# Order of averages in the norms of an eight-layer kernel, and where two scan layers make their constants

### What does this kernel compute?

```python
x: (8, 256, 16, 16)                       # float32, 2048 tokens of 256 channels
def _ln_c(v, eps=1e-06):                  # over channels
    m = jnp.mean(v, axis=1, keepdims=True)
    s = jnp.var(v, axis=1, keepdims=True)
    return (v - m) / jnp.sqrt(s + eps)
# _ln_t(t, eps=1e-05): the same over the channels of the tokens
x = x + L0_conv(_ln_c(x));  t = t + L0_ffn(_ln_t(t))    # layers 0, 1
x = x + L1_conv(_ln_c(x));  t = t + L1_ffn(_ln_t(t))    # layers 2, 3
x = x + L2_conv(_ln_c(x));  t = t + L2_ffn(_ln_t(t))    # layers 4, 5
x = x + L3_conv(_ln_c(x));  t = t + L3_ffn(_ln_t(t))    # layers 6, 7

# layer 2: constants of the scan order, from a (heads, 4) weight
s = jnp.sqrt(jnp.clip(jnp.abs(a * d - b * c), 0.001))
a, b, c, d = (a / s, b / s, c / s, d / s)
score = jnp.real(w) + 1.3 * jnp.imag(w);  perm = jnp.argsort(score)
# layer 3: constants of the buckets
scores = jnp.einsum('bnd,kd->bnk', _l2norm(x), _l2norm(means))
cluster_prompts = means @ prompt_weight.T
A = -jnp.exp(A_logs)                      # both
```

### Which lines change?

TensorE's order in all norms becomes four averages of X, then four averages of squares. In layer 2 the determinants are made between centring and scaling and the scores behind the scaling; ScalarE makes the root and the decay constants behind its part of the norm. In layer 3 the rows of means are scaled between centring and scaling, TensorE turns them behind its part of the norm, and VectorE copies the result behind the scaling; TensorE and ScalarE wait for that copy behind their parts of the norm.

```diff
     def norm_tensor(self, pe, layer, last=True):
-        for u in range(UNITS + 1):
-            if u < UNITS:
-                pe.wait_ge(self.summed, self.norm_nth(layer, u))
-                self.nc.tensor.matmul(self.bank(u), self.mean_m, self.XN[:, 1, u * UNIT:(u + 1) * UNIT], start=True, stop=True).then_inc(self.mean_ready, 1)
-            if u >= 1:
-                pe.wait_ge(self.squares_summed, self.norm_nth(layer, u - 1))
-                self.nc.tensor.matmul(self.bank(UNITS + u - 1), self.mean_m, self.SQ[(u - 1) % 2][:, 0, :], start=True, stop=True).then_inc(self.var_ready, 1)
+        for u in range(UNITS):
+            pe.wait_ge(self.summed, self.norm_nth(layer, u))
+            self.nc.tensor.matmul(self.bank(u), self.mean_m, self.XN[:, 1, u * UNIT:(u + 1) * UNIT], start=True, stop=True).then_inc(self.mean_ready, 1)
+        for u in range(UNITS):
+            pe.wait_ge(self.squares_summed, self.norm_nth(layer, u))
+            self.nc.tensor.matmul(self.bank(UNITS + u), self.mean_m, self.SQ[u % 2][:, 0, :], start=True, stop=True).then_inc(self.var_ready, 1)
 
 # layer 2, VectorE
+    def find_determinants(dve):
+        # the six operations on det, the last with then_inc(vector_step.sem, 1)
     def vector(dve):
         dve.wait_ge(k.unit_done, k.order[layer] * UNITS)
-        # the six operations on det
-        k.norm_vector(dve, layer, find_scores)
+        k.norm_vector(dve, layer, find_determinants)
+        find_scores(dve)
         dve.wait_ge(neg_a_ready.sem, neg_a_ready(1))
         V.tensor_scalar(neg_a, neg_a, -1.0, None, ALU.mult)
 # layer 2, ScalarE
     def scalar(act):
+        k.norm_scalar(act, layer, k.eps6, last=False)
+        A(neg_a, k.a_log1, ACT.Exp).then_inc(neg_a_ready.sem, 1)
         act.wait_ge(vector_step.sem, vector_step(DET))
         A(det[1], det[0], ACT.Sqrt).then_inc(root_ready.sem, 1)
-        A(neg_a, k.a_log1, ACT.Exp).then_inc(neg_a_ready.sem, 1)
-        k.norm_scalar(act, layer, k.eps6)
 # layer 3, TensorE
     def tensor(pe):
+        k.norm_tensor(pe, layer, last=False)
         pe.wait_ge(vector_step.sem, vector_step(2))
         # transposes of mean_rows into bank(0), products of means and prompt weights into bank(1)
         mm.then_inc(tensor_step.sem, 1)
         pe.wait_ge(prep_ready.sem, prep_ready(1))
-        k.norm_tensor(pe, layer, last=False)
         turn_tokens(pe, 0)
 # layer 3, VectorE
+    def find_mean_rows(dve):
+        V = nc.vector
+        dve.wait_ge(root_ready.sem, root_ready(1))
+        V.tensor_scalar(norm[:, 1:2], norm[:, 1:2], 1e-12, None, ALU.max)
+        dve.drain()
+        V.reciprocal(norm[:, 0:1], norm[:, 1:2])
+        dve.drain()
+        V.tensor_scalar(mean_rows, k.means, norm[:, 0:1], None, ALU.mult).then_inc(vector_step.sem, 1)
+        dve.wait_ge(neg_a_ready.sem, neg_a_ready(1))
+        V.tensor_scalar(neg_a, neg_a, -1.0, None, ALU.mult)
     def vector(dve):
         # mean_sq, its sum, columns, diag_d, memsets of table and prompts: as before
-        # the body of find_mean_rows
+        k.norm_vector(dve, layer, find_mean_rows)
         dve.wait_ge(tensor_step.sem, tensor_step(1))
         V.tensor_copy(columns[:, :, 0:buckets], bank(0)[:, 0:CT * buckets].rearrange("p (t n) -> p t n", n=buckets))
         V.tensor_copy(prompts[:, 64 + states:64 + 2 * states], bank(1)[0:buckets, 0:states])
         dve.drain().then_inc(prep_ready.sem, 2)
-        k.norm_vector(dve, layer)
 # layer 3, ScalarE
         A(neg_a, k.a_log2, ACT.Exp).then_inc(neg_a_ready.sem, 1)
+        k.norm_scalar(act, layer, k.eps5, last=False)
         act.wait_ge(prep_ready.sem, prep_ready(2))
-        k.norm_scalar(act, layer, k.eps5, last=False)
         copy_tokens(act, 0)
```

More of the change, by code:

```diff
@@ L1511, in tensor @@
         k.unit_end(pe, layer, UNITS - 1)
+    def find_determinants(dve):
+        V = nc.vector
+        mob = k.mob.rearrange("p (a h) -> p a h", h=heads)
+        V.tensor_tensor(det[0], mob[:, 0], mob[:, 3], ALU.mult)
+        V.tensor_tensor(det[1], mob[:, 1], mob[:, 2], ALU.mult)
+        dve.drain()
+        V.tensor_tensor(det[0], det[0], det[1], ALU.subtract)
+        dve.drain()
+        V.tensor_scalar(det[1], det[0], -1.0, None, ALU.mult)
+        dve.drain()
+        V.tensor_tensor(det[0], det[0], det[1], ALU.max)
+        dve.drain()
+        V.tensor_scalar(det[0], det[0], 0.001, None, ALU.max).then_inc(vector_step.sem, 1)
     def find_scores(dve):
@@ L1706, in vector @@
         V = nc.vector
-        mob = k.mob.rearrange("p (a h) -> p a h", h=heads)
         dve.wait_ge(k.unit_done, k.order[layer] * UNITS)
[L1709 to L1718, removed]
-        k.norm_vector(dve, layer, find_scores)
+        k.norm_vector(dve, layer, find_determinants)
+        find_scores(dve)
         dve.wait_ge(neg_a_ready.sem, neg_a_ready(1))
```

### What does the profiler show before the change?

The page is one execution under the profiler, slowest core; times in us unless marked ns, Lnnn a source line. Parts: engine busy times, 40 slices in busy tenths (PEclk is TensorE's granted clock), DMA queues, the critical chain, the costliest instruction groups (busy, mean ns, idle before and its releaser), DMA issues.

```text
span 1967.3 us, 22984 instructions
## 1 busy us (share of the span) xinstructions
PE 1460.1 (74%) x7296; PEld 1096.7 (56%) x7297; DVE 1016.4 (52%) x1730; ACT 594.9 (30%) x1147; POOL 341.9 (17%) x390
## 2 busy tenths in 40 slices
PE   3877565999995688756677765489639995785884
PEld 1444465999994355524333432379638992454872
DVE  4333334222224644635999999456463435546442
ACT  2333321333233354334434342311221112131222
POOL 0000002222220100000000000057404540003770
PEclk8978657999996779976887887789869996886997
DMA  8000060111102000032333332612442212201334
GB/s 306 1 0 0 0 214 25 36 37 38 35 30 96 0 0 0 1 128 78 107 107 108 107 108 75 214 64 91 139 171 67 69 64 94 59 32 54 101 100 136
DMA packets 91635, 152.22 MB, mean 77 GB/s; under 512 B 22893, under 2 KB 70702, under 8 KB 90414
## 3 DMA queue, kind: packets, MB, share of 16 engines
q1 hardware_dynamic: 74254, 107.66, 16.5%
q0 software_dynamic: 15744, 43.01, 6.7%
q10 hardware_dynamic: 1568, 0.71, 0.1%
HBM read 116.45 MB, written 34.90 MB: 77 GB/s over the span
## 4 chain that ended last, share of the span: by engine, by line
PE 52%; DVE 21%; DVEq 7%; ACT 6%; DMA 4%; issue 4%; POOL 3%; SPq 1%; ACTq 1%; POOLq 0%
PE PS L876 16%; PE PS L891 12%; DVE W L2163 7%; DVEq L2161 4%; PE PS L484 3%; PE PS L1326 2%; PE PS L525 2%; PE PS L863 2%; DMA W<-rows_y 1%; DVE W L2157 1%; POOL rows_y L794 1%; PE PS L212 1%; POOL S L790 1%; DMA S<-rows_x,SOURCE 1%; PE PS L889 1%
## 5 line engine op out<-in xcount | busy, mean ns | idle before, releaser
L790 POOL DMA_INDIRECT S<-rows_x,SOURCE x164 | 171.2, 1044 | 1199.2 <-DVE SOURCE L1054 1137.4
L876 PE MATMUL PS<-S 128*128 128x128 f32 x2872 | 359.6, 280 | 7.6 <-DVE S L1059 5.2
L876 PEld LDWEIGHTS PS<-S 128*128 128x128 f32 x2872 | 349.2, 196 | 19.1 <-DVE S L1059 8.8
L891 PE MATMUL PS<-W,S 128*128 x1092 | 254.4, 379 | 0.0
L2054 PE MATMUL PS<-W,WS 128*128 128x512 f32 x256 | 164.3, 801 | 94.3 <-DVE W L2166 94.3
L794 POOL DMA_INDIRECT rows_y<-S,TARGET x164 | 162.0, 988 | 305.4 <-DVE S L1079 201.3
L891 PEld LDWEIGHTS PS<-W,S 128*128 128x128 f32 x1092 | 198.7, 190 | 22.6 <-issue 0.3
L1059 DVE COPY S<-PS 128x256 f32<-128x256 f32 x164 | 69.6, 424 | 260.7 <-PE PS L863 260.7
L2054 PEld LDWEIGHTS PS<-W,WS 128*128 128x128 f32 x256 | 63.3, 260 | 187.4 <-DVE W L2166 111.9
L1065 DVE COPY S<-W 128x1024 f32 (+2 forms) x164 | 124.6, 760 | 75.9 <-issue 75.8
L1167 ACT ACTIVATE S<-PS 128x512 f32<-128x512 f32 (+1 forms) x125 | 66.3, 530 | 298.6 <-PE PS L876 298.6
(11 more groups left out here) (410 smaller groups left out, 1974.0 us busy)
## 6 DMA issues: line engine op xcount, KB each, us to landing
W<-in_w SPq DMA_DIRECT2D x2, 8192.0 KB, 24.8
W<-rows_y SPq DMA_DIRECT2D x32, 512.0 KB, 7.4
W<-in_w SPq DMA_DIRECT2D x4, 4096.0 KB, 12.8
W<-rows_bc SPq DMA_DIRECT2D x32, 512.0 KB, 4.9
WS<-rows_bc SPq DMA_DIRECT2D x32, 512.0 KB, 4.1
rows_x<-S SPq DMA_DIRECT2D x16, 512.0 KB, 6.8
W<-in_w SPq DMA_DIRECT2D x2, 2048.0 KB, 18.2
S<-rows_x,SOURCE POOLq DMA_INDIRECT x164
```

Source lines behind the costliest of these rows:

```text
L790: pool.indirect_dma_start(xc[j % DEPTH], None, k.dram["rows_x"], bass.IndirectOffsetOnAxis(k.SOURCE[:, j:j + 1], 0)).then_inc(xc_loaded[j ...
L876: mm = nc.tensor.matmul(up_block(s, f), up_w[q % ahead_w][:, ct, at_w * P:(at_w + 1) * P], xct[:, ct, :], start=memory or ct == 0, stop=me ...
L891: mm = nc.tensor.matmul(out[:, 0:CH], ht[hidden_at][:, f, :], w2[:, bass.ds(e, 1), f, :], start=f == 0, stop=f == inner - 1)
```

### How fast was the old version?

| | |
|---|---|
| median of 3 runs | 1968.69 us (1967.57 to 1969.83) |
| profiled execution | 1969.14 us, span 1967.3 us, mean granted clock 0.838 |
| busy: PE, DVE, ACT, POOL | 74%, 52%, 30%, 17% |
| layer 0: first average of X starts, last average of squares read | 13.06, 35.58 us |
| layer 2: the same | 631.07, 652.23 us |
| layer 3: the same | 860.78, 877.60 us |
| layer 6: the same | 1652.90, 1674.12 us |
| layer 2: scores made | 649.98 to 655.05 us |
| layer 3: last sum of X in layer 2; constants in front of the norm | 855.47; 856.08 to 860.78 us |

### What did the forecast say?

Each norm's path runs through three engines in turn, none full. Gains of 7 + 6 + 3 + 4 = 20 us at the slow level, 30 at the fast, likeliest 24, gave 1944.5 us, range 1937 to 1953.

### What happened to the run time?

The kernel now needs 1.1% less time.

| | before | after |
|---|---|---|
| median of 8 runs | 1968.77 us (1967.16 to 1971.47) | 1943.9 us (1939.84 to 1958.46) |
| ratio | | 0.9888, 95% interval 0.9861 to 0.9914 |
| profiled execution, span | 1969.14, 1967.3 us | 1943.79, 1941.9 us |
| mean granted clock | 0.838 | 0.841 |

The changed kernel is faster by 1.1%. By the medians that is 24.9 us, by the ratio 22 us (17 to 27). All ratios here leave out one run of the kernel with filled gaps, at 1981.12 us, which lies over 1.5% above the fastest of its kernel.

What follows compares the result with a forecast made beforehand.

Steps and rivals of the forecast that it cites:

- The main cause: All norms: centring waits 3.87 us behind TensorE's averages in a 5.7 us round; about 1.9 us per unit is left on VectorE.
- The two parts of it: Norms of layers 0, 2, 6: new order gains some 7, 6, 4 us; TensorE's faster level some 2 us more each.
- The hand-back in layer 3: Layer 3: tokens turn only after copies behind all four scalings, returning about 3.8 of 7 to 10 us, leaving 3 to 6.
- the middle of the two levels: All norms: total gain 20 us at TensorE's slow level, 30 us at the fast one; likeliest between, 24 us.
- the gains reach the end nearly whole: Behind the norms: everything is relative to them, so their gain should reach the kernel's end nearly whole.
- the strongest way to a slower kernel: Long matmul stages: denser stretches shift the granted clock, losing more than the norms give, some 1973 us; chance of slower 0.02.
- The scores cost nothing: Layer 2, behind the norm: scores of 5.1 us just fit VectorE's 5.49 us idle time behind the scaling and cost nothing.

### Why was the prediction right, and where two of its steps missed?

The forecast was 1944.5 us (1937 to 1953), faster; measured were 1943.9 us, ratio 0.9888. The cause was named rightly. That the forecast lies within 1 us of the median is in part luck, because two errors cancelled.

**The main cause** is the order of TensorE's averages. With that alone the kernel took 1947.63 us, 0.9873 of before; with the moved constants alone it took 1969.44 us, 0.9983 of before with an interval that holds 1. In the old order each centring waited 3.87 us for TensorE, which had to average the squares of the unit before and then X, so one unit took 5.70 us; now it takes 1.74 us, in which VectorE has no idle time.

**The two parts of it were named rightly**: an average no longer stands in the way, and averages of squares run at TensorE's 2.4 GHz level and not at 1.2 GHz. They went from 2.07 to 1.12 us, the granted clock of layer 2's averages from 0.58 to 0.81. With the old order and six more matmuls in each gap, whose results nothing reads, averages were as short (1.12 us) and the round 3.90 us: the faster level alone gives 5.0 us of the 9.3 us in layer 0 and 4.3 us of the 9.5 us in layer 2, the order the rest. The forecast had split them otherwise: 7 and 6 us for the order, some 2 us for the level. The Trainium skill, "TensorE: Matmul & The Clock Gate", section "Loop structure matters more than you think", says that the nesting decides whether matmuls stay warm (at the faster clock), and that work of VectorE beside dense matmuls does not end that. The traces agree as far as the dense part goes: four averages in one row, 13.48 to 20.16 us, and those behind them at 1.12 us.

**The hand-back in layer 3 was sized rightly**: 3.8 us were forecast, because the tokens are turned only when the copies behind all four scalings are made. The turning started 4.85 us behind the start of the scaling, where it had been 1.27 us, so the hand-back was 3.6 us. With the copies ahead of the scaling it was 1.37 us, and layer 3 was 3.5 us shorter. That layer gained 6.3 us, just above the 3 to 6 forecast.

**Missed: the middle of the two levels.** The forecast took a gain of 24 us, between 20 us with all averages at the slow level and 30 us at the fast. (Its own terms, 7, 6 and 4 us for layers 0, 2 and 6 with some 2 us more for each, and 3 us for layer 3, add up to 26 us at the fast level.) The norms went by the fast level: from the first average to the first work behind the norm 9.3 us less in layer 0, 9.5 in layer 2 (27.62 to 18.12) and 6.3 in layer 6 (26.94 to 20.60), and layer 3 gave 6.3, together 31.4 us.

**Missed: that the gains reach the end nearly whole.** About 6 us of the 31.4 were lost behind the norms: 3.3 in the body of layer 0, 1.7 in that of layer 2, 1.1 in that of layer 6. The instructions of TensorE are the same there, and it was busy longer with them at a lower granted clock: 584 matmuls in layer 0 for 159.96 us at 0.77 before and 163.74 us at 0.75 after, 570 in layer 2 for 158.75 us at 0.88 and 160.49 us at 0.87, 128 in layer 6 for 52.29 us at 0.80 and 53.19 us at 0.77. The forecast had named this as the strongest way to a slower kernel, with more lost than the norms give; it came at a fifth of what the norms gave. How much it is changes from trace to trace: the body of layer 0 took 220.42 and 220.48 us in two traces with the old order and nothing added, and 221.61, 223.67 and 226.17 us in three with the new one. In layer 2 the loss does not hang on the order, as it also stands in the kernel with the moved constants alone (198.44 us, before 196.73).

**The scores cost nothing at the end of their layer, as forecast, though they did not fit.** They were to go into the 5.49 us for which VectorE sat idle behind layer 2's scaling. They took 6.0 us there (647.46 to 653.44) and not 5.1, as one small operation group lasted 0.97 us, and they began only behind the scaling. The first convolution came 10.74 us behind the start of the scaling; with the order alone, which leaves the scores ahead of the scaling, it was 9.31 us. Yet the two bodies took 198.48 and 198.33 us. So a convolution that starts 1.4 us later made the layer's body 0.15 us longer.

**What the constants did in the stretches**: with the order alone, layer 2's scaling came 0.98 us later than in the whole change, as the first square waited for two table loads of 1.28 us, and layer 3's turning 1.1 us later. That is small against the 31 us.

### What carries over to other kernels?

Where one engine serves two steps of a pipeline in strict alternation, look at what its second step waits for: if it is the slowest hand-over, issue all of the first step ahead of it, as far as the buffers go. Moving small constants out of the way gave nothing here while the round itself was long (ratio 0.9983, interval 0.9961 to 1.0006), and a copy that other engines wait for belongs into the gap ahead of the long run of work, not behind it (3.5 us here). An instruction that starts later need not cost anything (here 1.4 us became 0.15): compare where the layer ends, in a kernel with and one without the move. When a stretch in front becomes shorter, compare the bodies behind it too, because the same instructions can be granted another clock.

### What was not expected of the hardware?

The same matmuls cost several microseconds more or less by the clock granted to them, and which it is changes between executions of the same instructions. Layer 0, from the scaling to the first image pair added, has the same instructions in all kernels. TensorE's busy time (first number behind the length of the stretch) and granted clock (third from the end) there, before, after, with the copy moved ahead, and with the gaps filled:

```profile
40.77:110.24 69.47, 55.16 (x185) 0.84 0.04 19
```

```profile
31.93:101.16 69.23, 54.92 (x185) 0.85 0.18 76
```

```profile
32.79:109.18 76.39, 62.08 (x185) 0.77 0.16 69
```

```profile
35.83:112.23 76.40, 62.08 (x185) 0.77 0.11 48
```

There are two lengths, about 69.4 and 76.4 us (69.51 with the constants alone, 70.29 with the order alone), and busy time accounts for the difference of 7 us. The transfers do not: 69.23 us was reached with a DMA share of 0.18, 76.40 us with 0.11. The second and third row come from kernels that are the same up to layer 3, so it is not an edit that sets the length. The next image pair took 48.67 us before (granted clock 0.85) and 57.43 us with the gaps filled (0.71). From the scaling on, layer 0 took 236.15 us with the gaps filled and 220.42 us before. That is why the profiled execution of the kernel with filled gaps took 1973.33 us although its norms were 14 us shorter. The spread of the runs goes with the mean granted clock as well: the changed kernel's eight runs reach from 1939.84 us (0.846) to 1958.46 us (0.837). The spread does not belong to the new order alone: the eight runs of the kernel before that stand beside the changed one lie within 4.3 us, but its 19 runs beside the experiments reach from 1966.0 us (0.837) to 1993.29 us (0.827). The Trainium skill, "TensorE: Matmul & The Clock Gate", section "What's actually happening", says that the same kernel can show another number of slow matmuls from run to run, by the phase of the activity monitor (the unit that sets TensorE's clock). The traces agree that the same matmuls are slow in one run and fast in another (62.08 and 54.92 us busy); that the phase decides it, no run here shows.
